# The experts' encoder: another order of root, square, variance and second layer, and of the first unit's preparations

### Which function is being tuned?

```python
h = _ln(jax.nn.relu(x @ ew1 + eb1) @ ew2 + eb2, eg, ebeta)   # the encoder; x is 64 images x 65 tokens x 128, h has 256
qkv = h @ aiw + aib                                          # then attention over the 65 tokens of an image, 16 heads
...
def _ln(x, g, b):
    m = x.mean(-1, keepdims=True)
    v = ((x - m) ** 2).mean(-1, keepdims=True)
    return (x - m) * lax.rsqrt(v + EPS) * g + b
```

### What was edited?

In each step TensorE computes the variance of tile k-2 before the second layer of tile k-1; ScalarE takes the root of tile k-2 before the square of tile k-1; VectorE takes the reciprocal of tile k-2 before the evictions of tile k-1. The weight scaling and splitting, and the first unit's patches, move one step forward. TensorE's first projections (`begin`) and the second unit's patches move from step 10 to step 11. ScalarE stores the first unit's keys in step 11, GpSimd masks them before the class queries, and TensorE gets a wait before it projects the second unit's keys.

```diff
 # GpSimd, attention start
+        mask_keys(base, 0, 0, base * GROUP)
         pool.wait_ge(self.first_kept, BASE + 2 * e + 1)
         mask_class(0, base * GROUP)
-        mask_keys(base, 0, 0, base * GROUP)
 # TensorE, attention unit
                 if s == 1 and self.unit_in(u, 1):
+                    if u == 0:
+                        pe.wait_ge(self.first_kept, BASE + 2 * e + 2)
 # ScalarE, attention start
-        self.act_keys(act, ps[:, 6, :], factor, base, 0)
 # TensorE, encoder step, after the first layer
+                    if live(2):
+                        pe.wait_ge(squared, BASE + at - 1)
+                        pe.wait_ge(rooted, BASE + at - 2)
+                        for kk in range(KD):
+                            mm = pe.matmul(ps[:, 4, 0:WIDE], mean[:, :], sq[:, par, kk, :],
+                                           start=(kk == 0), stop=(kk == KD - 1))
+                        mm.then_inc(varied, 1)
                     if live(1):
                         ...
                             mm.then_inc(h2_done, 1)
-                    if live(2):
-                        ...
-                        mm.then_inc(varied, 1)
-                laid_steps(body, {0: sum_vectors, 2: sum_values, 3: turn_most, 4: share_most, WSTEPS: begin})
+                laid_steps(body, {0: sum_vectors, 2: sum_values, 3: turn_most, 4: share_most, WSTEPS + 1: begin})
 # VectorE, encoder step
-                between = {1: gain_weights, 2: measure, 3: reduce_most, 4: size, 6: lambda: low_half(0),
-                           7: lambda: low_half(1).then_inc(w_low, 1), 8: begin_first,
-                           9: lambda: att.dve_split(dve, e * att.UNITS, 0, e * att.UNITS * GROUP), WSTEPS: begin_second}
+                between = {1: gain_weights, 2: measure, 3: reduce_most, 4: size, 5: lambda: low_half(0),
+                           6: lambda: low_half(1).then_inc(w_low, 1), 7: begin_first,
+                           8: lambda: att.dve_split(dve, e * att.UNITS, 0, e * att.UNITS * GROUP), WSTEPS + 1: begin_second}
+                    if live(2):
+                        dve.wait_ge(rooted, BASE + at - 1)
+                        ...
+                        dve.reciprocal(rs[:, par, :], sd[:, par, :]).then_inc(inverted, 1)
                     if live(1):
                         ...
                             dve.tensor_scalar(hc[:, (slot - 1) % RING, m, :], ps[:, 2 + m, 0:WIDE], b2c[:, m:m + 1], None,
                                               ALU.add).then_inc(h2_kept, 1)
-                    if live(2):
-                        ...
-                        dve.reciprocal(rs[:, par, :], sd[:, par, :]).then_inc(inverted, 1)
 # ScalarE, encoder step, after the first layer's relu
+                    if live(2):
+                        act.wait_ge(varied, BASE + at_ - 1)
+                        ...
+                        act.activation(sd[:, par, :], ps[:, 4, 0:WIDE], ACT.Sqrt, bias=eps[:, 0:1]).then_inc(rooted, 1)
                     if live(1):
                         ...
                         act.activation(sq[:, 1 - par], hc[:, (slot - 1) % RING], ACT.Square).then_inc(squared, 1)
-                    if live(2):
-                        ...
-                        act.activation(sd[:, par, :], ps[:, 4, 0:WIDE], ACT.Sqrt, bias=eps[:, 0:1]).then_inc(rooted, 1)
-                laid_steps(body, {5: raise_weights})
+                laid_steps(body, {4: raise_weights, WSTEPS + 1: lambda: att.act_keys(act, ps[:, 6, :], factor[:, 0:1], e * att.UNITS, 0)})
```

More of the change, by code:

```diff
@@ L1607, in body @@
                     at = e * STEPS + k
+                    if live(2):
+                        dve.wait_ge(rooted, BASE + at - 1)
+                        if live(4):
+                            dve.wait_ge(h_ready, BASE + at - 3)
+                        dve.reciprocal(rs[:, par, :], sd[:, par, :]).then_inc(inverted, 1)
                     if live(1):
@@ L1614, in body @@
                                               ALU.add).then_inc(h2_kept, 1)
-                    if live(2):
-                        dve.wait_ge(rooted, BASE + at - 1)
-                        if live(4):
-                            dve.wait_ge(h_ready, BASE + at - 3)
-                        dve.reciprocal(rs[:, par, :], sd[:, par, :]).then_inc(inverted, 1)
                 laid_steps(body, between)
@@ L1645, in body @@
                                            bias=vec[:, at + m:at + m + 1]).then_inc(h1_kept, 1)
+                    if live(2):
+                        act.wait_ge(varied, BASE + at_ - 1)
+                        if live(4):
+                            act.wait_ge(inverted, BASE + at_ - 3)
+                        act.activation(sd[:, par, :], ps[:, 4, 0:WIDE], ACT.Sqrt, bias=eps[:, 0:1]).then_inc(rooted, 1)
                     if live(1):
@@ L1650, in body @@
                         act.activation(sq[:, 1 - par], hc[:, (slot - 1) % RING], ACT.Square).then_inc(squared, 1)
-                    if live(2):
-                        act.wait_ge(varied, BASE + at_ - 1)
-                        if live(4):
-                            act.wait_ge(inverted, BASE + at_ - 3)
-                        act.activation(sd[:, par, :], ps[:, 4, 0:WIDE], ACT.Sqrt, bias=eps[:, 0:1]).then_inc(rooted, 1)
                 def raise_weights():
```

### What did one profiled run look like?

The page is one execution under the profiler, slowest core; times in us unless marked ns, Lnnn a source line. Parts: engine busy times, 40 slices in busy tenths (PEclk is TensorE's granted clock), DMA queues, the critical chain, the costliest instruction groups (busy, mean ns, idle before and its releaser), DMA issues. The chain is left out here.

```text
span 4189.3 us, 98294 instructions
## 1 busy us (share of the span) xinstructions
PE 3695.9 (88%) x36068; PEld 2265.2 (54%) x36068; DVE 2841.8 (68%) x5015; ACT 2150.3 (51%) x4378; POOL 1278.5 (31%) x1076
## 2 busy tenths in 40 slices
PE   5869689979988998952999999999999959999998
PEld 4645346646655655631555555555555527666665
DVE  8966568858858857876666666666666664555555
ACT  4536437737746755755444444444444445555554
POOL 0027537627726736744000000000000003444443
PEclk8889899989999999975999999999999978999999
DMA  8910100010010011025111111111111131111111
GB/s 174 176 33 0 52 18 2 1 56 2 0 42 16 0 42 32 0 87 157 46 50 48 45 48 50 48 44 48 49 49 43 49 103 52 54 53 53 53 53 30
DMA packets 392895, 205.07 MB, mean 49 GB/s; under 512 B 151221, under 2 KB 386474, under 8 KB 392106
## 3 DMA queue, kind: packets, MB, share of 16 engines
q1 hardware_dynamic: 392354, 203.09, 18.9%
q10 hardware_dynamic: 392, 0.03, 0.0%
HBM read 145.55 MB, written 57.51 MB: 48 GB/s over the span
## 5 line engine op out<-in xcount | busy, mean ns | idle before, releaser
L1827 PE MATMUL banks<-l_w,l_xs 128*64 128x512 f16 x6240 | 722.3, 381 | 15.0 <-DVE l_xs L1875 14.2
L1827 PE MATMUL banks<-l_w,l_hs 128*64 128x512 f16 x6144 | 705.8, 379 | 1.7 <-DVE l_hs L1881 1.7
L1827 PEld LDWEIGHTS banks<-l_w,l_xs 128*64 128x64 f16 x6240 | 344.6, 110 | 330.7 <-issue 25.6
L1827 PEld LDWEIGHTS banks<-l_w,l_hs 128*64 128x64 f16 x6144 | 348.3, 110 | 316.7 <-DVE l_hs L1881 2.2
L194 POOL MEMSET h_ident<- 128x128 f32 x1 | 0.2, 204 | 1444.3 <-POOLq L81 1444.3
L985 POOL TENSOR_TENSOR ax_p<-ax_p,ax_ri 128x520 f32<-128x520 f32 (+1 forms) x256 | 320.0, 1251 | 267.4 <-DVE ax_ri L1185 267.4
L1932 DVE SCALAR_TENSOR_TENSOR l_gates<-banks,l_unscale,l_bias 128x1024 f32<-128x1024 f32 x260 | 333.8, 1284 | 96.1 <-PE banks L1827 94.7
L1988 ACT ACTIVATE l_gates<-l_gates 128x768 f32<-128x768 f32 x260 | 219.1, 843 | 347.4 <-DVE l_gates L1932 347.4
L2259 PE MATMUL banks<-h_mem,h_w 128*128 128x320 f16 x2496 | 357.9, 300 | 1.0 <-DMA h_mem<-mem_scratch 1.0
L2554 ACT ACTIVATE h_work<-banks,h_bias,h_factor 128x320 f32<-128x320 f32 x312 | 192.3, 616 | 262.8 <-PE banks L2259 259.1
L2259 PEld LDWEIGHTS banks<-h_mem,h_w 128*128 128x128 f16 x2496 | 244.4, 98 | 94.9 <-issue 1.6
(11 more groups left out here) (306 smaller groups left out, 7180.4 us busy)
## 6 DMA issues: line engine op xcount, KB each, us to landing
image<-in_x_dram SPq DMA_DIRECT2D x192, 196.0 KB
l_x<-x_scratch SPq DMA_DIRECT2D x130, 256.0 KB, 3.0
mem_scratch<-l_hs SPq DMA_DIRECT2D x520, 64.0 KB, 1.9
h_mem<-mem_scratch SPq DMA_DIRECT2D x104, 320.0 KB, 3.7
x_scratch<-x_out SPq DMA_DIRECT2D x4, 4160.0 KB, 16.4
raw_in<-in_L_ffn_attn_in_w_dram SPq DMA_DIRECT2D x4, 768.0 KB, 4.5
h_scratch<-x_out SPq DMA_DIRECT2D x1, 2080.0 KB, 6.5
z_scratch<-z SPq DMA_DIRECT2D x1, 2080.0 KB, 11.6
```

The costliest lines, as they stand in the source:

```text
L1827: mm = pe.matmul(ps[d * HALF:(d + 1) * HALF, 2 * z + n, :], lhsT, w_of[e][:, d, kk, b, n * 512:(n + 1) * 512], start=(kk == 0 and turn_ == ...
```

### What were the times without the change?

| what | before |
|---|---|
| median of three runs | 4191.71 us |
| the profiled execution | 4191.02 us |
| span of its trace | 4189.3 us |
| TensorE matmul busy | 3695.9 us (88%) |
| VectorE busy | 2841.8 us (68%) |
| ScalarE busy | 2150.3 us (51%) |
| GpSimd busy | 1278.5 us (31%) |

### What was expected?

The prediction took the encoder's VectorE and ScalarE program order, closed into a 7.1 us chain per step, as the bound. Per expert +9.5 - 2.4 - 1.0 = +6.1 us, +24 us for four: 4216 us, range 4207 to 4228.

### Did it help?

The edit cost 0.82% of the run time.

| what | before | after |
|---|---|---|
| median | 4191.16 us (4 runs) | 4227.32 us (4 runs, 4222.06 to 4228.75) |
| the profiled execution | 4191.02 us | 4226.21 us |
| span of its trace | 4189.3 us | 4224.5 us |

The changed kernel takes 1.0082 times as long, with a 95% interval of 1.0064 to 1.0099: 36.2 us slower in the medians, 35.2 us in the two traces.

A forecast was written before the change was run, and what follows sets the result against it.

The forecast's parts named there:

- The loop: Encoder step after the change: reciprocal, eviction, square, variance and root in one chain, 7.1 us a step, 9.5 us more per expert.
- The old step: Encoder step before the change: VectorE's and ScalarE's program order sets it, reciprocals 6.06 us apart on average.
- Other work hidden in the gaps: Regular encoder steps: TensorE's two layers and VectorE's weight work fit into the chain's gaps and no longer cost.
- The earlier start: Start of each encoder: first variance need not wait for the second layer, so the first reciprocal comes 2.4 us sooner.
- The early key mask: End of each encoder: first unit's keys masked before class queries exist, one GpSimd multiply leaves the path, 1.0 us saved.

### Why was the prediction right about the direction and too small?

The main cause of the slowdown is VectorE's program order: the reciprocal of one tile was put ahead of the evictions of the next. Reciprocal, eviction, square, variance and root then stand in one chain that closes on itself every step, and the step grew from 6.06 us on average to 7.10. One link of this chain is a program order, reciprocal before evictions; in the other four each operation needs what the one before it made. With VectorE's order put back alone (and ScalarE's weight raise one step later with it) the kernel took 4193.73 us, against 4227.32 with the whole change and about 4192 without it. In the traces the four encoders of these kernels took 330.23, 365.50 and 335.35 us together.

- **The loop.** It was forecast as 7.1 us a step, from the five durations and 0.2 us of hand-overs. It measured 7.10 us between reciprocals; over the nine intervals of the last encoder 64.53 us, where 64 were forecast and 54.53 stood before. This step held. One of the nine intervals was 7.70 us, as the root stood behind ScalarE's weight raise of 1.56 us: 0.60 us per expert that the forecast lacked.
- **The old step.** The forecast had it ordered by VectorE and ScalarE, from VectorE's wait of 1.46 us. The trace of the kernel before points to TensorE instead in the regular steps: from 1545 to 1558 us it was busy 13.00 of 13.00 us, and its second layers began 5.58 us apart with no wait between. The longest steps behind the average of 6.06 us, 7.64 and 7.95 us, are those where other work of VectorE delayed an eviction. The sum used the measured average, so this cost it nothing.
- **Not TensorE's order.** TensorE's wait of 1.25 us in front of the variance is a result of the loop. With TensorE's order as new as in the change and only VectorE's put back, the wait was 0.28 us; with TensorE's order put back and the others new, the kernel took 4358.03 us. ScalarE's order was put back in no run; by the waits in the code it cannot be put back alone, as the square would wait for the eviction, the eviction for the reciprocal, and the reciprocal for a root that stands behind the square.
- **Other work hidden in the gaps.** Weight halves, patches and projections were forecast to cost nothing inside the loop, and VectorE's wait before the reciprocal stayed above 1.3 us in the regular steps, so they did not. The moves of this work alone, on the old orders, took 1.0007 times the old time (0.9997 to 1.0016): neither gain nor loss that the runs can tell.
- **The earlier start.** The first reciprocal was to come 2.4 us sooner, as the first variance no longer waits for a second layer. From the first eviction to the first reciprocal it was 9.12 us before and 5.92 after, so 3.2 us. The variance came 2.28 us sooner behind the square; another 1.01 us is the root, which began 0.52 us behind the variance in place of 1.53, as the load of its table on ScalarE (1.28 us) no longer stands behind the second square. That part the forecast lacked.
- **The early key mask: this step failed.** It was to save 1.0 us per expert, as one multiply of GpSimd leaves the path. It left it, but it now runs while VectorE splits the class tokens, and that split takes 1.10 us where it took 0.27 us; with the mask alone put back in its old place the split took 0.27 us again, and TensorE's projections behind it 0.87 us in place of 1.36. From the last reciprocal to the class product it was 10.24 us before and 10.02 after, 0.22 us saved; with the mask back in its old place it was 9.94, so the early mask had no part in that.
- **TensorE's clock: not in the sum.** The longer waits leave TensorE idle, and in the first encoder the clock was granted at 0.66 between 595 and 605 us, after a wait of 2.65 us: the variance took 3.14 us in place of 1.66, the second layer 4.58 in place of 2.96. The two intervals there were 8.58 and 7.71 us, 2.1 us above two steps of 7.10. In the other three encoders the same wait cost no clock, nor in the first encoder of the kernel with the mask alone put back. The kernel before had such a loss too: its first projections of the attention, behind a wait of 2.31 us, took 4.35 and 4.42 us in the second and the last encoder, with the clock granted at 0.62 and 0.60, and 2.79 us in the other two at 1.00; in the changed kernel they wait for nothing and take 2.78.

Over the four encoders the nine intervals grew by 43.70 us, where 38.0 were forecast; the first reciprocal came 12.89 us sooner in place of 9.6; the end behind the last reciprocal became 0.66 us shorter in place of 4.0. The sum is 30.15 us against 24.4. That the start gave 3.3 us too much and the end 3.3 us too little is luck. The other 5.7 us are the loop's: 2.1 us of clock in the first encoder, 2.4 us of the weight raise, and the rest mostly the old encoders, of which the forecast took one with a clock loss (54.53 us for its nine intervals, 54.46 in the other such encoder, 53.76 and 53.77 in the two without). Of the remaining 5 us between the traces 3.3 lie in front of the first encoder, in code that was not changed; in two kernels without the slowdown this front part ended 5.9 us apart. So the time came out just inside the range, 4227 against its upper end of 4228, with shares of clock and front part that nobody had reckoned.

The windows of the kernel after that show the clock (length, then busy time and count of TensorE, weight loads, VectorE, ScalarE and GpSimd, the granted clock as a share of 2.4 GHz, share and rate of the transfers):

```profile
590.00:595.00 5.00, 3.83 (x11) 1.73 (x10) 3.68 (x4) 0.92 (x2) 0.45 (x1) 1.00 0.00 0
595.00:605.00 10.00, 7.52 (x12) 3.58 (x12) 4.37 (x4) 1.79 (x3) 3.36 (x2) 0.66 0.00 0
605.00:610.00 5.00, 4.28 (x28) 3.02 (x28) 1.99 (x1) 1.91 (x3) 0.07 (x1) 1.00 0.02 3
```

### What carries over to other kernels?

In a software pipeline over several engines, moving an operation forward in one engine's order can close a chain that leads from it, through the other engines, back to itself one step later: write down that chain, add its durations, and compare with the old step (here 7.10 us against 6.06). Serving the older tile first looks like it shortens the latency of a tile, and here it did bring the first reciprocal 3.2 us sooner, but it put a 2.75 us operation in front of the eviction that the square, and behind it the variance and the root, wait for. A wait in front of an operation is no proof that this operation is badly placed; put each engine's order back alone and see which wait goes.

### What did the runs show of the hardware that was not expected?

GpSimd and VectorE held each other up. In the changed kernel's last expert GpSimd's mask ran from 1628.29 to 1629.32; VectorE's split is recorded from 1628.36 and ended at 1629.46, 0.14 us after the mask, where it takes 0.27 us alone. It goes both ways: where VectorE's weight half began 0.16 us ahead of GpSimd's scaling (1560.87 us, before), it took 0.92 us and the scaling 2.56; where the scaling began 0.86 us ahead (1583.45 us, after), it took 1.94 us and the weight half 1.89. The Trainium skill, page "SBUF — State Buffer", section "SBUF: two separate sides", says of the port pair that the two engines share that it is "an exclusive lock, not a bandwidth split": against a VectorE instruction in a 2-port mode, or one with two inputs in SBUF where GpSimd reads SBUF too, the engine that starts first holds the pair for its whole instruction and the other blocks. The 0.83 us added to the split and the two orders above agree with it.

A wait of TensorE can cost twice. With TensorE's order put back alone it waited 4.60 us in a step of the last encoder, and the second layer behind that wait took 4.68 us in place of 2.96 with the clock granted at 0.72. The Trainium skill, page "TensorE: Matmul & The Clock Gate", section "What's actually happening", gives two clock levels, 1.2 GHz for an idle TensorE and 2.4 GHz for a busy one; the variance's 3.14 us against 1.66 in the changed kernel's first encoder fit the two. Why a wait of 2.65 us cost the clock in the first encoder and not in the other three, and one of 2.31 us in the kernel before in two encoders of four, these runs leave open.
